# Layer 0's last stage: the bias of the state projection added by VectorE from a repeated row, in place of 32 products with a row of ones

### What is the reference?

```
s[b, t, :]  = h[b, t, :] @ Wo.T + bo                       # state projection, bo has 128 elements
y[b, t, :]  = gate0 * expert_first + gate1 * expert_second # the two rows that the experts left in memory
x[b, t, :] += silu(y[b, t, :]) * s[b, t, :]
```

### Which lines change?

The bias row is loaded into all 128 partitions, as 128 copies of the row of 128 elements, in place of one. PE leaves out the product of a row of ones with the bias, and each remaining product starts and stops its own accumulation. DVE adds the bias to the bank in place, one instruction of 128 x 512 for each sequence, as soon as the bank is ready, and then waits for silu and closes the sequence as before.

```diff
-    bo = sb("bo", [1, D], c=ph0)
+    bo = sb("bo", [P, D], c=ph0)
...
-    S.dma_start(bo[:], a["l0_bo"]).then_inc(*w0_sem.one(16))
+    S.dma_start(bo[:], a["l0_bo"].to_broadcast([P, D])).then_inc(*w0_sem.one(16))
...
                 own = bank[b][:, q * D:(q + 1) * D]
-                mm(own, HT[:, q * P:(q + 1) * P, b], M["l0_wo"][:], stop=False)
-                last = mm(own, rk("ones")[0:1, :], bo[:], start=False)
+                last = mm(own, HT[:, q * P:(q + 1) * P, b], M["l0_wo"][:])
             last.then_inc(s0_m, 1)
...
             sg = sg0[b % 4][:]
+            V.wait_ge(s0_m, b + 1)
+            tt(tokens(bank[b][:]), tokens(bank[b][:]), bo[:].unsqueeze(1).to_broadcast([P, NQ, D]), ALU.add
+               ).then_inc(sx0, 1)
             V.wait_ge(silu0, b + 1)
-            V.wait_ge(s0_m, b + 1)
+            V.wait_ge(sx0, 2 * b + 1)
             tt(sg, sg, tokens(bank[b][:]), ALU.mult).then_inc(sx0, 1)
-            V.wait_ge(sx0, b + 1)
+            V.wait_ge(sx0, 2 * b + 2)
             tt(x_tiles(b), x_tiles(b), sg, ALU.add).then_inc(x0_done, 1)
```

### What does the profiler show before the change?

How to read it: one execution, slowest core, us unless ns; L and a number is a source line. 1 busy time by engine, 2 the same in 40 slices (tenths; PEclk the granted TensorE clock), 3 DMA queues, 4 the chain that set the end, 5 groups by cost and what they waited for, 6 DMA issues and landing times.

```text
span 1681.0 us, 22222 instructions
## 1 busy us (share of the span) xinstructions
PE 1242.1 (74%) x6242; PEld 669.2 (40%) x6242; DVE 954.3 (57%) x2500; ACT 737.0 (44%) x1911; POOL 492.6 (29%) x469
## 2 busy tenths in 40 slices
PE   5203999996944878779787797837668998888980
PEld 3101777673321424325242342415124554544550
DVE  5643777548356687876878876427344243534224
ACT  4443666541310556555555566614023344343343
POOL 1274444304032241423315233003761121111120
PEclk7555999956955778878787896857569999999995
DMA  9311222221013133222232322000110010000005
GB/s 343 112 53 48 59 58 58 64 78 50 1 37 96 21 99 88 54 96 35 92 68 72 104 35 90 15 17 9 53 49 24 23 29 24 26 26 26 22 22 153
DMA packets 74069, 102.07 MB, mean 61 GB/s; under 512 B 15353, under 2 KB 52770, under 8 KB 73506
## 3 DMA queue, kind: packets, MB, share of 16 engines
q1 hardware_dynamic: 63602, 80.08, 17.4%
q0 software_dynamic: 9344, 20.07, 3.6%
q10 hardware_dynamic: 1008, 0.51, 0.1%
HBM read 71.25 MB, written 30.29 MB: 60 GB/s over the span
## 4 chain that ended last, share of the span: by engine, by line
PE 60%; DVE 17%; POOL 8%; issue 7%; ACT 4%; DMA 3%; SPq 1%; ACTq 0%; DVEq 0%; POOLq 0%
PE bank L101 54%; DVE qmax L1134 5%; PE bank L195 5%; POOL x_scr L1760 4%; POOL x_scr L659 4%; DVE xn_l L95 3%; DMA yk<-y_scr 1%; DVE ub L98 1%; DVE X L92 1%; PE bank L1660 1%; DVE st_l L173 1%; DVE hT L634 1%; ACT ex L1080 1%; DVE XE L95 1%; ACT ST L530 1%
## 5 line engine op out<-in xcount | busy, mean ns | idle before, releaser
L1134 DVE TENSOR_REDUCE qmax<-bank 128x1 f32<-128x512 f32 x512 | 328.9, 684 | 136.8 <-PE bank L101 131.9
L1080 ACT ACTIVATE ex<-bank 128x512 f32<-128x512 f32 x512 | 277.7, 594 | 205.7 <-PE bank L101 204.3
L101 PE MATMUL bank<-QS,KS 32*128 32x512 f32 x512 | 149.8, 576 | 63.2 <-DVE qmax L1134 54.9
L101 PE MATMUL bank<-KS,QS 24*128 24x512 f32 x512 | 159.4, 589 | 15.7 <-DVE qmax L1134 10.2
L98 DVE SCALAR_TENSOR_TENSOR ub<-ST,decay,BXT 128x8 f32<-128x8 f32 x511 | 114.9, 225 | 97.9 <-ACT ST L530 79.3
L101 PE MATMUL bank<-ex,VA 128*32 128x512 f32 x1024 | 167.3, 732 | 0.0
L1765 POOL DMA_INDIRECT y_scr<-yb,di x72 | 70.2, 975 | 317.9 <-ACT yb L1722 313.2
L530 ACT ACTIVATE ST<-ub 128x8 f32<-128x8 f32 x512 | 106.0, 207 | 125.2 <-DVE ub L98 105.6
L101 PEld LDWEIGHTS bank<-QS,KS 32*128 32x128 f32 x512 | 57.5, 211 | 219.3 <-ACT ex L1080 206.8
L92 DVE TENSOR_TENSOR vy<-ge,bank 128x512 f32<-128x512 f32 x72 | 49.5, 687 | 140.4 <-PE bank L101 124.3
L664 POOL DMA_INDIRECT y_scr<-yb,di x72 | 68.7, 955 | 112.4 <-ACT yb L561 110.0
(11 more groups left out here) (299 smaller groups left out, 2267.6 us busy)
## 6 DMA issues: line engine op xcount, KB each, us to landing
ST<-gate_d SPq DMA_DIRECT2D x32, 512.0 KB, 5.6
x_scr<-in_fill SPq DMA_DIRECT2D x2, 4680.0 KB, 19.1
xb<-x_scr SPq DMA_DIRECT2D x144, 65.0 KB
yk<-y_scr SPq DMA_DIRECT2D x16, 512.0 KB, 4.1
QS<-qhl SPq DMA_DIRECT2D x96, 64.0 KB
w<-in_l_w SPq DMA_DIRECT2D x16, 256.0 KB, 4.6
scb<-in_l_s SPq DMA_DIRECT2D x16, 256.0 KB, 5.8
y_scr<-yb,di POOLq DMA_INDIRECT x144
```

What stands on the lines that cost most here:

```text
L101: return PE.matmul(o, l, r, start=start, stop=stop)
L1080: A.activation(ex[:, n % 8, :], se_bank[n % 3][:], ACT.Exp, scale=SM_SCALE).then_inc(ex_sem, 1)
L1134: V.tensor_reduce(qmax[:, b % 2, r, 4 * g + q:4 * g + q + 1], sc_bank[j % 3][:], AX_X, ALU.max).then_inc(mx_sem, 1)
```

### How fast was the old version?

| | us |
|---|---|
| time, median of 3 runs | 1677.52 |
| lowest and highest of the 3 | 1672.52, 1680.57 |
| time of the profiled execution | 1682.32 |
| span of the profiled execution | 1681.0 |
| PE busy, of the span | 1242.1 (74%) |
| DVE busy | 954.3 (57%) |
| ACT busy | 737.0 (44%) |
| POOL busy | 492.6 (29%) |

### Did it help?

Change in run time: -1.5%.

Four runs of the changed kernel gave a median of 1654.23 us (1643.15 to 1667.54), against 1679.05 us for the kernel before with the runs beside them (1672.52 to 1682.92): a ratio of 0.985, 95% interval 0.9812 to 0.9888. Six more runs, in a later set, gave 1656.12 us against 1680.06 us, ratio 0.9888 (0.9825 to 0.9952).

What follows compares the result with a forecast made beforehand. PE's unbroken 47.95 us was taken to bound the end of layer 0, then DVE's rounds of 3.4 us; the stage ending at 364.4 instead of 380.4 us gave 1677.5 - 16 = 1661.5 us, range 1655 to 1669 us.

Steps and rivals of the forecast that it cites:

- the sum: Whole kernel: 1677.5 us less 16 us, all on the path since layer 1 waits for all of X, gives 1661.5 us.
- What bounded the stage: End of layer 0: PE's unbroken 47.95 us, 128 instructions from 330.98 to 378.93 us, sets the end near 380.4 us.
- The new limit: End of layer 0 after the change: DVE becomes the limit, 3.4 us a round, six rounds ending at 362.2 us.
- the other three parts: DVE's gating, multiply and add in each round: 2.67 us without a wait, before the bias add.
- the last closing: End of the stage on DVE: three passes after the six rounds, from 362.2 us to 364.4 us.
- PE's own time: PE in the stage without 32 bias products: 32 x 0.77 us from 331, ending near 355.6 us, about 23 us sooner.
- The step that failed: From stage to whole kernel: the stage's 16 us, all on the path, taken as the whole gain.
- The rival named ahead: Layer 1's clock: 15 us of full-clock PE work falls to half clock, costing 15 us, 1676.5 us; no separate chance given.

Runs made afterwards that it cites:

- both forms of the bias: Against the changed kernel, PE does the 32 bias products again on the path while DVE also adds the bias row; median 1670.46 us, ratio 0.9957.

### Why was the prediction right in the stage and too small in the sum?

**What bounded the stage: right, and the main cause of the gain.** The prediction said that PE's unbroken 48 us, half of it bias products, set the end of layer 0. The stage fell from 49.83 to 33.70 us in the traces, 16.1 us, for a forecast of 16 us; in a second trace of the changed kernel it took 34.59 us, 15.2 us less. With PE's bias products put back on the path and DVE's add kept, the stage was 50.9 us again; so the missing products are the cause, and not DVE's new form.

**The new limit: right, with errors that cancelled.** The prediction said that DVE's order of passes would set the end, in rounds of 3.4 us. They took 3.17 us. Without the bias add a round took 2.37 us and the stage 26.95 us, so the add costs 0.80 us a round, not 0.72 us, but the other three parts 2.37 us, not 2.67 us. Over six rounds that won 1.4 us. Against that, the expert rows landed later behind the end of the recurrence (ACT waited 5.22 us for the first ones, 5.03 us before, and 0.77 us more for the second, where it had not waited, and DVE stood idle for 0.89 us ahead of its second gating, 0.25 us before), which cost 0.8 us, and the last closing took 2.6 us in place of the 2.2 us forecast, with DVE idle for 0.46 us between its add and its multiply. So that the sum of the stage came out to 0.1 us is partly luck; the second trace's stage is 0.9 us longer.

**PE's own time: wrong, without a price.** The prediction gave PE 24.6 us for the products that are left, by their distance from the bias products behind them. They took 15.56 us. The difference is not the clock: at 0.50 of full speed, 17 instructions (of the weights) fell into 4.20 us after the change and 11 (of both kinds) into 4.00 us before (columns: the stretch and its length in us, busy time and instructions of PE, PEld, DVE, ACT and POOL, granted clock, DMA share, GB/s; before, then after).

```profile
331.00:335.00 4.00, 4.00 (x11) 2.88 (x12) 0.00 (x0) 0.00 (x0) 0.00 (x0) 0.50 0.40 136
```

```profile
329.80:334.00 4.20, 4.17 (x17) 4.20 (x18) 0.00 (x0) 0.00 (x0) 0.00 (x0) 0.50 0.47 138
```

PE was off the path by then, so it cost the sum nothing.

**The step that failed: that the gain is 16 us and nothing else moves.** The mean of ten runs of the changed kernel, 1655.1 us, lies 24.0 us (standard error 3.3 us) below the mean of 38 runs of the kernel before, 1679.1 us: 16.1 us of stage and 7.9 us that the sum had no term for. The prediction put what the clock does behind layer 1 at nothing, without a reason. In the traces that part lies in layer 2, whose instructions are the same. It took 575.70 us in the profiled execution before (clock 0.80) and 554.56 us in the one after (0.83), and PE was busy in it for 448.74 and 428.55 us, so PE's own instructions make up 20.2 us of the 21.1 us. Over eleven traces of ten kernels it took 554 us five times, 561 us once and 572 to 582 us five times, with the clock at 0.83 to 0.84, 0.82 and 0.79 to 0.80.

Nearly all of the scatter goes with the time at half clock. It is 2 x (1 - mean clock) x span for each run. With the stage of each kernel, as its trace shows it, taken off both it and the time, one straight line through 103 runs of the ten kernels gives 0.45 us for each us at half clock (standard error 0.01 us), with 2.2 us of scatter about it. The ten kernels' remaining times at equal time at half clock lie within 3 us of each other (1623.6 to 1626.5 us). The changed kernel spent 16.9 us less at half clock outside the stage than the kernel before in the mean (604.3 against 621.2 us), and 16.9 x 0.45 = 7.6 us, nearly the whole 7.9 us.

**That part does not belong to what the change does.** Adding time to the kernel before bought it as well: with three idle DVE passes (2.2 us) ahead of layer 1 its mean fell by 7.9 us (ratio 0.9917, 0.9887 to 0.9946), with both forms of the bias, a stage 1.1 us longer, by 9.4 us, and with one idle pass of 0.7 us by 6.4 us, the last not clear of noise by itself. And adding 2.2 us of waiting to the changed kernel took it away: 12.0 us below the kernel before, with a stage 13.4 us shorter. With the same idle passes in both kernels, the change was worth 24.0 us (none), 24.6 us (one) and 4.1 us (three), with standard errors from 3 to 6 us; the average of the three, 17.6 us, is near the stage's 16.1 us. With 15.8 us of waiting, which put layer 1 back to its old start, the changed kernel was level with before (mean 1677.4 us, standard error 5.8 us). The reading of this is that a shift changes the moment at which layers 1 and 2 meet the rises and falls of the clock, and that the kernel before met them badly in most runs. That a small shift changes the clock in layer 2 is measured; that the moment is what does it is argued and not shown. Three of the 38 runs of the kernel before took 1658.8 to 1663.2 us. Its fastest run and the changed kernel's, 1658.79 and 1643.15 us, are 15.6 us apart, the stage's 16.1 us again.

The Trainium skill, in "TensorE: Matmul & The Clock Gate", Part 1, says that the watching of the clock gate runs freely and that the same kernel differs from run to run by where it stands at the start. The runs fit that, though none shows where it stood at a kernel's start. It also puts the penalty of the clock's ramp below 1% of a typical kernel span; here the 38 runs of one kernel spread over 32 us, 1.9%, so the measurement decides.

**The rival named ahead:** a clock that costs layer 1 15 us. The clock was indeed the larger unknown, but layer 1 took 186.84 us before and 185.96 us after; it moved layer 2, the other way.

**What stays open:** which moment is good can't be forecast from these runs. Where layer 2 starts in the span doesn't tell it: with the bias products put back off PE's path it began at 549.45 us and took 575.33 us, in the changed kernel at 549.14 us and 554.56 us. The groups have 5 to 11 runs, with means uncertain by 1 to 6 us (standard error). That a shift of 2.2 us moves a mean by more than its noise is measured (12.0 us, standard error 3.3 us, in the changed kernel), and the three shifted forms of the kernel before together (26 runs, 1670.9 us) lie 8.2 us (standard error 2.2 us) below its own mean; that a shift of 0.7 us does so is not shown by either kernel alone.

### What carries over to other kernels?

A product with a row of ones, put in to add a bias, can cost PE as much as the real product when the two take turns; where PE's chain ends the stage and another engine waits for it, move the bias there, and count the rounds of that engine for the new end. Where the granted clock goes up and down within a later stage, a saving ahead of that stage comes with a scatter of its own: forecast the saving, widen the range by what single runs of the kernel spread, and test an unexplained extra gain by adding idle work of a few lengths, each to both kernels, since what can be bought with waiting isn't a merit of the change.

### What did the runs show of the hardware that was not expected?

- PE was busy for the whole of 331 to 379 us before and the granted clock stayed at half (0.50, 1.2 GHz) throughout. With the weights' products alone, at the same place, it was at half until 334 us and at full speed (1.00, 2.4 GHz) in the stretch from 336 us on. A PE that is busy doesn't have the full clock for that alone.
- At full clock the products of the weights were no faster. All 64 instructions took 15.56 us, 0.24 us each, and in that trace they start 0.24 us apart at half clock and at full clock alike. PEld was busy for the whole of both stretches (4.20 us of 4.20 us at 0.50, 4.00 us of 4.00 us from 336 to 340 us at 1.00).
- Taking turns was the dear part of the bias products. At half clock instructions of 1 x 128 start 0.21 us apart in a row of their kind and those of 128 x 128 0.24 us apart, about 0.9 us for two and two by that estimate; in turns, at half clock too, the four took 1.50 us. At full clock those of 1 x 128 start 0.11 us apart.
- Two DVE passes over 128 x 512, one after the other, start 0.72 us apart, and the same pass in the middle of a round cost 0.80 us.
